# A two-layer attention and routing kernel: first head stacks built within SBUF, maxima negated from PSUM, attention rows scaled by ScalarE

**Profile.** The page is one execution under the profiler, slowest core; times in us unless marked ns, Lnnn a source line. Parts: engine busy times, 40 slices in busy tenths (PEclk is TensorE's granted clock), DMA queues, the critical chain, the costliest instruction groups (busy, mean ns, idle before and its releaser), DMA issues.

```text
span 387.6 us, 6934 instructions
## 1 busy us (share of the span) xinstructions
PE 284.1 (73%) x2032; PEld 193.6 (50%) x2032; DVE 273.2 (70%) x895; ACT 168.4 (43%) x389; POOL 127.0 (33%) x210
## 2 busy tenths in 40 slices
PE   1007498698698788999899344405599999999995
PEld 0001154355355455656457121103378888888884
DVE  7419568678789897888423889883678887888531
ACT  3301257566466376767752100001125545654531
POOL 3003434574728465222334301011322334133200
PEclk9999999789989699999999655555559999999999
DMA  4498668766859374720033000000000000000001
GB/s 113 128 187 178 135 143 169 150 159 144 196 127 165 103 139 89 155 36 3 2 113 105 2 1 0 0 1 0 0 1 3 27 2 27 27 27 1 27 27 54
DMA packets 19741, 28.73 MB, mean 74 GB/s; under 512 B 3538, under 2 KB 17794, under 8 KB 18178
## 3 DMA queue, kind: packets, MB, share of 16 engines
q1 hardware_dynamic: 19714, 28.40, 32.2%
HBM read 19.82 MB, written 8.39 MB: 73 GB/s over the span
## 4 chain that ended last, share of the span: by engine, by line
PE 31%; DVE 25%; issue 13%; POOL 12%; DMA 6%; ACT 5%; SPq 5%; DVEq 1%; POOLq 1%; ACTq 0%
PE pv_bank L979 4%; DMA q_parts_dram<-q_parts 4%; POOL rstd L343 3%; PE score_bank L951 3%; PE scoret_bank L963 3%; POOL xn L361 3%; PE rows_bank L1222 3%; DMA xs<-in_x_dram 2%; PE score_bank L1203 2%; PE turned_bank L1140 2%; SPq L225 2%; POOL var_eps L341 2%; PE pv_bank L1140 2%; DVE junk L601 2%; DVE row_max L512 2%
## 5 line engine op out<-in xcount | busy, mean ns | idle before, releaser
L512 DVE TENSOR_REDUCE row_max<-score_bank 128x2 f32<-128x512 f32 x128 | 83.3, 686 | 32.4 <-PE score_bank L951 30.2
L792 ACT ACTIVATE probs<-scoret_bank 128x512 f32<-128x512 f32 x128 | 72.9, 597 | 41.9 <-PE scoret_bank L963 40.8
L951 PE MATMUL score_bank<-k_stack,q_stack 96*128 96x256 bf16 x256 | 56.5, 309 | 36.3 <-DMA q_stack<-q_parts_dram 25.5
L963 PE MATMUL scoret_bank<-q_stack,k_stack 98*128 98x256 bf16 x256 | 52.6, 291 | 4.2 <-DMA q_stack<-neg_rows 2.2
L951 PEld LDWEIGHTS score_bank<-k_stack,q_stack 96*128 96x128 bf16 x256 | 21.4, 107 | 62.0 <-DVE row_max L512 25.9
L979 PE MATMUL pv_bank<-probs,values 128*32 128x256 f32 x512 | 37.3, 413 | 0.0
L341 POOL TENSOR_SCALAR var_eps<-mv 128x1 f32<-128x1 f32 x48 | 9.1, 190 | 82.3 <-DVE mv L544 39.0
L963 PEld LDWEIGHTS scoret_bank<-q_stack,k_stack 98*128 98x128 bf16 x256 | 25.2, 104 | 13.1 <-ACT probs L792 5.2
L343 POOL TENSOR_TENSOR rstd<-var_eps,minus_half 128x1 f32<-128x1 f32 x48 | 26.5, 553 | 9.1 <-POOL var_eps L341 9.1
L1222 PE MATMUL rows_bank<-k_stack,probs 128*128 128x256 f32 x128 | 29.4, 383 | 0.0
L1222 PEld LDWEIGHTS rows_bank<-k_stack,probs 128*128 128x128 f32 x128 | 23.7, 191 | 2.9
(11 more groups left out here) (189 smaller groups left out, 603.5 us busy)
## 6 DMA issues: line engine op xcount, KB each, us to landing
k_parts_dram<-k_parts SPq DMA_DIRECT2D x24, 128.0 KB
q_parts_dram<-q_parts SPq DMA_DIRECT2D x24, 128.0 KB
k_stack<-k_parts_dram SPq DMA_DIRECT2D x8, 384.0 KB, 4.9
q_stack<-q_parts_dram SPq DMA_DIRECT2D x8, 384.0 KB, 6.8
ctx<-in_ctx_dram SPq DMA_DIRECT2D x8, 256.0 KB, 3.6
xs<-in_x_dram SPq DMA_DIRECT2D x8, 256.0 KB, 4.4
k_stack<-k_parts_dram SPq DMA_DIRECT2D x8, 256.0 KB, 7.5
q_stack<-q_parts_dram SPq DMA_DIRECT2D x8, 256.0 KB, 8.5
```

The costliest lines, as they stand in the source:

```text
L512: dve.tensor_reduce(row_max[:, b % 2, :, h], score_bank[step % 2][:, :].rearrange("p (m n) -> p m n", m=2), AX.X, ALU.max).then_inc(s["max ...
L792: act.activation(probs[:, t % 8, :], scoret_bank[t % 2][:, :], ACT.Exp).then_inc(s["exp_done"], 1)
L951: ins = pe.matmul(score_bank[step % 2][:, m * D:(m + 1) * D], q_stack[0:QROWS, slot, h, i, m * P:(m + 1) * P], k_stack[0:QROWS, slot, h, i ...
L963: ins = pe.matmul(scoret_bank[t % 2][:, k * D:(k + 1) * D], k_stack[0:SROWS, slot, h, i, k * P:(k + 1) * P], q_stack[0:SROWS, slot, h, i, ...
```

**Timings so far.**

| what | value |
| --- | --- |
| median of the runs | 396.15 us |
| profiled execution, its own time | 389.52 us |
| its span | 387.6 us |
| PE, DVE, ACT, POOL busy | 284.1, 273.2, 168.4, 127.0 us |
| moved by DMA | 28.73 MB in 19,741 packets |
| matmul clock granted, mean | 0.881 of full |

**Computes.**

```python
def _L0_xattn_ref(q, k, v):                 # q = layernorm(x), k = v = ctx_2048
    qh = q.reshape(b * h, d // h, m)        # 8 heads a batch, 16 channels, 256 columns
    kh = k.reshape(b * h, d // h, -1)
    vh = v.reshape(b * h, c // h, -1)
    qk = jnp.einsum('bdm,bdn->bmn', qh, kh) * scale
    sm = jax.nn.softmax(qk, axis=-1)
    ret = jnp.einsum('bmn,bcn->bcm', sm, vh)
    return ret.reshape(b, c, m)

x = x + _L0_xattn_ref(_layernorm(x), ctx_2048, ctx_2048)
x = x + _L0_ffn_ref(_layernorm(x), ...)     # router of 16 experts; each takes its top 128 of 2048 rows
x = x + _L1_xattn_ref(_layernorm(x), ctx_2048, mask)
x = x + _L1_ffn_ref(_layernorm(x), ...)     # the best 64 rows of each batch through a GELU network
```

**Modification.** Units 0 and 1 (`DIRECT = 2`) no longer pass through DRAM: the parts are kept in six places of SBUF, repeated as the stack needs them, and each head is moved from there by one transfer for keys and one for queries. The parts have two buffers. The maxima are transposed in float32 and negated and split when they are read from PSUM. ScalarE scales the attention rows, GpSimd prepares only scale and shift. The router takes the first twelve batches four at a time, the constants and masks of later stages are made at batches 14 and 15, and TensorE's, VectorE's and ScalarE's small steps are placed elsewhere between the heads. Some tiles share storage with tiles that are dead by then. The expert bias is added a batch at a time.

```diff
-        q_parts = sb("q_parts", [P, 3, 2 * D], BF16)
+        q_parts = sb("q_parts", [P, 2, 6, 2 * D], BF16)
-        k_parts = sb("k_parts", [P, 3, 2 * D], BF16)
+        k_parts = sb("k_parts", [P, 2, 6, 2 * D], BF16)
+        DIRECT = 2
+        K_SLOTS, Q_SLOTS = (0, 3, 5), (0, 1, 2)
...
+        def load_query(eng, h, u):
+            eng.dma_start(q_stack[0:QROWS, u % SLOTS, h].rearrange("p b n -> p (b n)"),
+                          q_parts[h * C:(h + 1) * C, u % 2]).then_inc(head_signal(u, h), 16)
...
+            def load_keys(u, heads):
+                if heads[0] == 0:
+                    wait_apart(sp, s["k_split"], u + 1)
+                    wait_apart(sp, s["k_copied"], 2 * u + 2)
+                for h in heads:
+                    sp.dma_start(k_stack[0:QROWS, u % SLOTS, h].rearrange("p b n -> p (b n)"),
+                                 k_parts[h * C:(h + 1) * C, u % 2]).then_inc(head_signal(u, h), 16)
...
-            write_k_parts(0)
-            write_q_parts(0)
-            load_stacks(0)
-            write_k_parts(1)
-            write_q_parts(1)
+            load_keys(0, range(0, 8))
+            load_queries(0, range(4, 8))
+            load_keys(1, range(0, 8))
             load_in(2)
-            load_stacks(1)
+            load_queries(1, range(0, 5))
+            load_neg_rows(0)
+            load_queries(1, range(5, 8))
             load_in(3)
-            load_neg_rows(0)
...
             # GpSimd, scale_rows(b)
-                pool.tensor_scalar(xn[:, i, :], xs[:, b, :], mv[:, i, 0:1], rstd[:, i:i + 1],
-                                   ALU.subtract, ALU.mult).then_inc(s["xn_ready"], 1)
+                pool.tensor_scalar(shift[:, i:i + 1], mv[:, i, 0:1], rstd[:, i:i + 1], -1.0,
+                                   ALU.mult, ALU.mult).then_inc(s["shift_ready"], 1)
...
             # ScalarE
+            def scale_rows(b):
+                i = b % 2
+                act.wait_ge(s["shift_ready"], b + 1)
+                if b > 1:
+                    act.wait_ge(s["xn_t"], b - 1)
+                act.activation(xn[:, i, :], xs[:, b, :], ACT.Identity, bias=shift[:, i:i + 1],
+                               scale=rstd[:, i:i + 1]).then_inc(s["xn_ready"], 1)
...
+            for h in range(4):
+                load_query(act, h, 0)
...
             # the negated maxima
-                dve.tensor_scalar(neg_parts[:, i, :, 0, :], row_max[:, i, :, :], -1.0, None, ALU.mult).then_inc(s["neg_high"], 1)
+                act.activation(neg_rows[:, b % 2, 0, :], small_bank[0:NH, 0:D], ACT.Copy, scale=-1.0).then_inc(s["neg_high"], 1)
+                dve.scalar_tensor_tensor(neg_rows[:, b % 2, 1, :], small_bank[0:NH, 0:D], -1.0, neg_rows[:, b % 2, 0, :],
+                                         ALU.mult, ALU.subtract).then_inc(s["neg_copied"], 1)
...
             # VectorE, in the loop over the batches
-                if p == 5:
+                if p == NB - 2:
                     constants()
-                if p == 7:
+                if p == NB - 1:
                     masks()
...
             # TensorE, in the loop over the batches
                 both(0)
+                if p > 2:
+                    xn_t(p - 3)
                 both(1)
...
                 both(2)
-                if p > 2:
-                    router(p - 3)
+                if p > 0:
+                    values_half(p - 1, 1, 0)
                 both(3)
                 if p > 0:
-                    values_of_four(p - 1, 1)
+                    values_half(p - 1, 1, 1)
                 both(4)
+                if p in (7, 11, 15):
+                    turn_logits((p - 7) // 4)
...
                 both(6)
-                if p % 2 == 0 and p // 2 + 1 < NU:
-                    ctx_t(p // 2 + 1)
+                values_half(p, 0, 0)
                 both(7)
-                if p > 1:
-                    xn_t(p - 2)
-                values_of_four(p, 0)
+                values_half(p, 0, 1)
...
             # GpSimd, behind the attention stage
-            for t in range(NU):
-                wait_apart(pool, s["yw_done"], t + 1)
-                pool.tensor_tensor(y[:, 2 * t:2 * t + 2, :], y[:, 2 * t:2 * t + 2, :],
-                                   eb_rows[:, 0:D].unsqueeze(1).to_broadcast([P, 2, D]), ALU.add).then_inc(s["yb_done"], 1)
+            for b in range(NB):
+                wait_apart(pool, s["yw_done"], b // 2 + 1)
+                wait_apart(pool, s["cand_ready"], 4 * min(b, DIGITS - 1) + 1)
+                pool.tensor_tensor(y[:, b, :], y[:, b, :], eb_rows[:, 0:D], ALU.add).then_inc(s["yb_done"], 1)
```

More of the change, by code:

```diff
@@ L190, in build_program @@
         neg_loaded = [sem("s_neg_loaded0"), sem("s_neg_loaded1")]
+        first_loaded = [sem("s_first_loaded%d" % g) for g in range(NH // 2)]
+        slot_loaded = [sem("s_slot_loaded%d" % i) for i in range(SLOTS)]
+        x_loaded = sem("s_x_loaded")
         in_loaded = [sem("s_in_loaded%d" % u) for u in range(NU)]
@@ L239, in load_stacks, with load_queries @@
                 for first, rows in ((0, 3 * C), (3 * C, 2 * C), (5 * C, C)):
-                    sp.dma_start(k_to[first:first + rows], k_rows[3 * C - rows:3 * C]).then_inc(s["stacks_loaded"], 16)
-                    sp.dma_start(q_to[first:first + rows], q_rows[0:rows]).then_inc(s["stacks_loaded"], 16)
+                    sp.dma_start(k_to[first:first + rows], k_rows[3 * C - rows:3 * C]).then_inc(slot_loaded[slot], 16)
+                    sp.dma_start(q_to[first:first + rows], q_rows[0:rows]).then_inc(slot_loaded[slot], 16)
+            def load_keys(u, heads):
[5 more added lines that the diff above has]
+                                 k_parts[h * C:(h + 1) * C, u % 2]).then_inc(head_signal(u, h), 16)
+            def load_queries(u, heads):
+                if u > 0 and heads[0] == 0 or u == 0:
+                    wait_apart(sp, s["q_split"], u + 1)
+                    wait_apart(sp, s["q_copied"], 2 * u + 2)
+                for h in heads:
+                    load_query(sp, h, u)
             def load_neg_rows(b):
@@ L367, in _ @@
             root_q(0)
+            wait_apart(pool, s["q_split"], 1)
+            rest_k(1)
+            low_k(1)
             root_q(1)
+            rest_q(1)
+            low_q(1)
+            pool.memset(values[:, NB // 2:NB, :, :, C:2 * C].rearrange("p b k h c -> p (b k h) c"), 1.0).then_inc(s["values_ones"], 1)
             rest_k(2)
@@ L510, in maximum @@
                 step = NH * b + h
+                if b > 1 and h == 0:
+                    dve.wait_ge(s["max_t"], b - 1)
                 dve.wait_ge(s["scores_ready"], step + 1)
@@ L558, in _, with take_four_logits @@
-            for p in range(NB + 3):
-                if p + 2 < NB:
-                    for h in range(4):
-                        maximum(p + 2, h)
-                if 0 <= p - 2 < NB:
-                    add_x1(p - 2)
-                if 0 <= p - 3 < NB:
-                    take_logits(p - 3)
-                if p % 2 == 0 and p // 2 + 3 < NU:
-                    stats_q(p // 2 + 3)
-                if p == 5:
+            def take_four_logits(g):
+                if g == 0:
+                    dve.wait_ge(s["w_router"], 16 * 5)
+                dve.wait_ge(s["lgt_turned"], g + 1)
+                dve.tensor_tensor(logits[:, 4 * g:4 * g + 4, :], rows_bank[:, D:D + P].rearrange("p (b e) -> p b e", b=4)[:, :, NE:2 * NE],
+                                  eb_rows[:, D:D + NE].unsqueeze(1).to_broadcast([P, 4, NE]), ALU.add).then_inc(s["lg4_done"], 1)
@@ new lines, in _, with next_maximum @@
+            for h in range(NH):
+                maximum(0, h)
+                if h == 4:
+                    copy_query_high(1)
+                    copy_query_mid(1)
+            for h in range(NH):
+                maximum(1, h)
+                if h == 1:
+                    low_neg(0)
+                if h == 4:
+                    stats_q(2)
+            for p in range(NB):
+                heads = list(range(NH)) if p + 2 < NB else []
+                v = p // 2 + 3
+                def next_maximum():
+                    if heads:
+                        maximum(p + 2, heads.pop(0))
+                next_maximum()
+                if p % 2 == 0 and v < NU:
+                    stats_q(v, next_maximum)
+                else:
+                    next_maximum()
+                    next_maximum()
+                if p + 1 < NB:
+                    low_neg(p + 1)
+                next_maximum()
+                if p > 1:
+                    add_x1(p - 2)
+                next_maximum()
+                if p > 1:
+                    stats_1(p - 2)
+                next_maximum()
+                if p > 1:
+                    aggregate_1(p - 2)
+                if p in (7, 11, 15):
+                    take_four_logits((p - 7) // 4)
+                next_maximum()
+                if p > 0:
+                    invert(p - 1)
+                next_maximum()
+                if p > 0:
```

(138 more changed lines are left out.)

264 lines of the change are left out of this document (152 added, 112 removed).

**Effect.** The kernel now needs 4.8% less time.

The changed kernel took 371.19 us, the median of four runs (369.22 to 372.74), against 393.02 us for the kernel before beside it (389.88 to 399.03). The ratio is 0.952, with a 95% interval of 0.944 to 0.960; it leaves out two slower executions of the kernel before (396.15 and 399.03 us), whose other two took 389.88 and 389.90 us, so that like compared with like gives a gain of 18.7 us. The profiled execution took 371.28 us; its span is 369.5 us against 387.6.

What follows compares the result with a forecast made beforehand. Chains, not a single engine, were taken to bound the attention stage. Gains of 16.5 us (start), 11 (nine batches) and 1.5 (late batches), less 2 given back, made -27 us: from 396.15 to 369 us, range 357 to 383.

Steps and rivals of the forecast that it cites:

- The start, 16.5 us earlier: Start of attention: units 0 and 1 skip DRAM; first score near 16 us, first exponential near 30, 16 to 17 us earlier.
- Nine batches, 11 us: Attention from the first exponential to 142.03 us: nine batches fall from 10.6 to 9.4 us each, saving 11 us.
- Two buffers for the parts: Attention's nine batches: double buffering of the parts, one of three changes together expected to bring 10.6 us to 9.4 each.
- Constants and masks: Moved to the last batches: counted in the nine batches' 11 us, with 2 us given back there for VectorE building them.
- The scaling: Attention rows' 1.23 us scaling, just ahead of values products: moved to ScalarE behind the next batch, within the 11 us.
- Late batches, 1.5 us: Later attention: five batches at 8.6 us each fall to 8.3, saving 1.5 us.
- The digit search and the mixture stage stay: Stages outside attention: no change in time was forecast for the digit search or the mixture stage.
- The strongest way to the other side: Attention: slow pieces starve units 1 and 2, ScalarE work adds 1 us a batch: 408 us; slower by over 2%: 0.03.

**Why the prediction was right, and where it missed.**

The prediction was 369 us, in a range of 357 to 383; measured were 371.19 us. The total lies closer than its terms, and that is luck. Forecast were 27 us of gain, measured were 18.1 us between the two profiles, and 18.7 against the 389.88 and 389.90 us of the kernel before. The sum started from 396.15 us, where the kernel before took 389.83 and 390.95 us beside the experiments; from 389.83 the same 27 us would have given 363 us. The main cause of the result is the one it named first: the stacks of the first two units are built within SBUF, and attention starts earlier. (A unit is two batches.) With those two units sent through DRAM again, without the copies that only the new way needs, and nothing else undone, the kernel took 382.05 us, 10.9 us more than the changed kernel. Two smaller causes carry most of the rest: with the attention rows scaled by GpSimd again it took 376.53 us (5.3 us), with the expert bias added in pairs again 375.88 us (4.7 us). By their profiled spans the three are worth 8.0, 4.9 and 3.9 us, 16.8 of the 18.1. Each was undone alone, and they do not simply add up: the three differences of the medians make 20.9 us, more than the whole gain.

- **The start, 16.5 us earlier: mechanism right, size off, measured 11.7.** The first score came at 15.04 us, 16 was forecast; the first exponential came at 35.18 us, 30 was forecast. Of these 11.7 us 9.1 go back when the two units pass through DRAM; the other 2.6 were not traced to a part of the change. The step that missed took only the issue of the transfers as the limit. In the trace a VectorE copy that takes 0.42 us for unit 0 takes 2.54 us for unit 1, beside GpSimd's subtraction and fill, and stops the maxima for that time; and at 34.13 us TensorE still waits for unit 1's queries, whose last three transfers were issued from 29.82 us on.
- **Nine batches, 11 us: the step that failed, measured 4.5.** The prediction let unit 2, the first whose stacks still pass through DRAM, arrive "just in time". TensorE waited 5.28 us for it, and a wait of 2.2 us more for stacks came between batches 7 and 8. The head start is not what made unit 2 late: with units 0 and 1 through DRAM as well the wait was 4.70 us. Loading unit 4's inputs and the router's weights earlier left most of the wait (4.69 us, and 371.64 us in all). What exactly sets the time that unit 2's stacks take is open.
- **Two buffers for the parts.** Their share was not measured alone. In the kernel before ScalarE waited 2.7 us at 71 us for the parts to be written out before it could refill them; the changed kernel has no such wait. What the chain that ended last has in its place is the reading of the query stacks from DRAM, 9% of the span.
- **Constants and masks: no part of it.** With them built in batches 5 and 7 again, the kernel took 371.61 us. The prediction counted them into the gain of the middle and then charged 2 us for them at the end; the end did lose 1.5 us, but it loses the same with the constants early. In fact more than 1.5 us is lost there: with the bias added in pairs again that stretch took 31.54 us against 28.54 before and 30.08 in the changed kernel, so the smaller additions hide half of a loss of 3.0 us. Its cause was not isolated; new places of TensorE's last steps are a candidate.
- **The scaling: right that it pays, wrong in how.** The prediction argued that it stood ahead of each batch's last values product. But the late batches take 8.6 us with the scaling on either engine, and its price lies elsewhere: GpSimd, which spent 1.23 us a batch on it against 0.27 for the shift that it makes now, also prepares the next unit's queries, for which ScalarE waits between two exponentials. With the scaling on GpSimd that wait was 2.1 to 2.4 us in place of 1.1 to 1.3, TensorE ran short of work, its granted clock fell to 0.50 for some microseconds, and three of the four alternate batches between the third and the tenth took 2.1 to 2.6 us more (the fourth was as slow, 11.6 us, with the scaling on ScalarE, where stacks came late). With GpSimd's order turned round, scaling last, the queries came early and the rows late, TensorE waited up to 5.55 us for them, and the kernel took 404.54 us.
- **Late batches, 1.5 us: none.** From batch 9 to 14 it is 43.98 us against 43.90. The forecast of 8.3 us a batch left TensorE no gap at all: from batch 9 to 13 it is busy for 33.2 of 35.5 us at its full clock, which is 8.3 us a batch. The chain that ended last, which in the kernel before ran here through VectorE's statistics and GpSimd's scaling, now runs through TensorE and ScalarE.
- **"The digit search and the mixture stage stay": half wrong.** The mixture stage, the loop of the last layers, did (126.1 us against 126.0). The search fell from 44.58 to 40.91 us. The diff had GpSimd's additions of the expert bias, now one to a digit, with their new wait on the search's digits, and the trace of before had VectorE instructions of 1.17 to 1.25 us among ones of 0.15, each beside a GpSimd addition; the prediction did not put the two together. The Trainium skill, SBUF — State Buffer, section "SBUF: two separate sides", says that VectorE and GpSimd share a pair of ports under an exclusive lock, that a VectorE instruction with two SBUF inputs needs it against a GpSimd one that reads SBUF, and that the loser waits for the whole of the other's instruction. The traces agree: the search's update of the threshold has two SBUF inputs of one element and takes 1.18 us beside an add of 1.26 us, 0.15 us otherwise. The copy that took 2.54 us fits a wait for GpSimd as well: it ends 0.28 us after GpSimd's fill does. No run moved the fill to test it.

The strongest way to the other side was pieces that land too slowly from 16 partitions, so that units 1 and 2 starve the batches, and longer batches by ScalarE's added work. Little of it came: the first score ran 6.0 us after the first key transfer was issued, TensorE waited 1.62 us for unit 1's queries, and the late batches kept their 8.6 us. The wait for unit 2 did come, but with the first units through DRAM nearly as long.

**What to carry to other kernels.**

Look for the trip that comes before any engine can start: time saved there can arrive at the end nearly whole, as 8.0 of 9.1 us did here. Then follow the next unit as well: a trip that was estimated to end "just in time" kept TensorE waiting for 5.3 us. Treat a helper engine by whom it keeps waiting, not by its busy share: GpSimd was busy for 32% of the span, and one microsecond of its work a batch was worth 5.3 us. Where a tiny instruction of VectorE takes as long as one of GpSimd's beside it, time the latter so that it falls beside VectorE's longer ones that are not slowed (here comparisons of 0.47 us).

**What the runs showed of the hardware.**

- A VectorE instruction on 128x1 took 0.15 us alone and 1.17 to 1.25 us beside a GpSimd addition of 1.26 us. The accumulating comparisons of 128x256 took 0.47 to 0.48 us whether an addition ran beside them or not.
- A VectorE copy of 128x1024 in bfloat16 took 0.42 us, and 2.54 us beside a GpSimd subtraction and fill.
- Transfers of one head from 16 partitions to 96 rows of 1 KB cost SyncE 0.71 us each to issue for the first eight (5.69 us) and 0.63 us each for the next eight (5.05 us); the writes to DRAM took 0.63 us each.
- A short gap in TensorE's supply came with a loss longer than the gap: in the run with the scaling on GpSimd, TensorE worked 1.00 us of 2, and within the next 4 us its granted clock fell to 0.50 (1.2 GHz); score matmul pairs then took 0.61 to 0.64 us, against 0.38 to 0.39 at the full clock (2.4 GHz). A wait longer by 0.7 us went with a batch longer by 2.2 us.
